# Mixture-of-experts output: rows added to the output by indirect DMAs, in place of gathers at the end

## The diff under test

Each scattered row grows from 256 to 260 words and carries its token number, both gates and its first expert's number. The places start out with zeros and numbers of spare rows behind the output, which the change appends to it. SyncE stores the sum of input and shared network as the base of the output. Per expert VectorE reads token numbers and weights from the loaded rows (`slots`), scales each evicted row tile, and GpSimd adds the three row tiles to the output by indirect DMAs (`add_rows`), one expert behind the other. The low part of the second layer's weights moves from GpSimd to VectorE. The tables `early` and `results`, the index arithmetic and the gathers are gone.

```diff
+                for e in range(E):
+                    part = dram["places"][e]
+                    sp.dma_start(part[0:(RT - 1) * P, :].rearrange("(r p) w -> p r w", p=P),
+                                 vacant[:, 0:RT - 1, :]).then_inc(g.places_clear, 16)
...
# SyncE, experts
+                def base(t):
+                    sp.wait_ge(s["y_ok"], t + 1)
+                    sp.dma_start(dram["out"][t * P:(t + 1) * P, :], g.x[:, t, :]).then_inc(base_out, 16)
...
+                        at(sp, q["slots_ok"], i, 2, par + 1)
                         carry(sp, g.sp_passed)
                         places(i * 2 + (par + 2), par)
-                    if not isinstance(i, int) or i + par > 0:
-                        store(i, par - 1)
...
-                store(LAST, 1)
-                for t in range(TT):
-                    sp.wait_ge(q["sum_ok"], TT + t + 1)
-                    sp.dma_start(dram["out"].rearrange("b (t p) d -> (b t) p d", p=P)[t], g.x[:, t, :]).then_inc(q["result_out"], 16)
# GpSimd
-                    at(pool, q["w2h_ok"], i, 2, e + 1)
-                    pool.tensor_tensor(down[p][1][:, :, :], down_raw[p][:, :, :], down[p][0][:, :, :].bitcast(F32),
-                                       ALU.subtract).then_inc(q["w2l_ok"], 1)
+
+                def add_rows(i, e):
+                    p = e % 2
+                    at(pool, q["scaled_ok"], i, 2 * RT, RT * (e + 1))
+                    at(pool, added[1 - p], i, 16 * RT, 16 * RT * (1 if e == 1 else 0))
+                    carry(pool, g.pool_passed)
+                    for r in range(RT):
+                        n = rows_of[r]
+                        pool.indirect_dma_start(dram["out"], bass.IndirectOffsetOnAxis(ap=target[p][0:n, r:r + 1], axis=0),
+                                                y[p][0:n, r, :], None, compute_op=ALU.add).then_inc(added[p], 16)
...
                 def one(i, par, left):
+                    if isinstance(i, int) and i + par == 0:
+                        pool.wait_ge(base_out, 16 * TT)
+                    else:
+                        add_rows(i, par - 1)
                     if left > 1:
                         low_of_w(i, par + 2)
...
-                    for t in range(TT):
-                        pool.indirect_dma_start(back[k][:, t, :], None, table,
-                                                bass.IndirectOffsetOnAxis(ap=g.gather[:, t, k:k + 1], axis=0)
-                                                ).then_inc(back_in[k][t], 16)
+                add_rows(LAST, 1)
+                for p in range(2):
+                    pool.wait_ge(added[p], 16 * RT * E // 2)
# VectorE
-                link(dve.tensor_reduce(rank[:, :, :], counts[:, :, :, 0:3], AX.X, ALU.add))
...
-                    link(dve.tensor_tensor(g.share[:, :, k], part2[:, :, 0], part2[:, :, 1], ALU.add))
...
+                def low_of_down(i, e):
+                    p = e % 2
+                    at(dve, q["w2h_ok"], i, 2, e + 1)
+                    dve.tensor_tensor(down[p][1][:, :, :], down_raw[p][:, :, :], down[p][0][:, :, :].bitcast(F32),
+                                      ALU.subtract).then_inc(q["w2l_ok"], 1)
+
+                def slots(i, e):
+                    p = e % 2
+                    at(dve, rows_in[p], i, 32, 32 * (e // 2 + 1))
+                    at(dve, added[p], i, 16 * RT, 16 * RT * (e // 2))
+                    dve.tensor_copy(target[p][:, :], rows[p][:, :, TOKEN])
+                    at(dve, q["slots_ok"], i, 2, e)
+                    dve.tensor_tensor(gain[:, :], rows[p][:, :, SHARE0], rows[p][:, :, SHARE1],
+                                      ALU.subtract).then_inc(q["gain_ok"], 1)
+                    at(dve, q["gain_ok"], i, 4, 2 * e + 1)
+                    dve.scalar_tensor_tensor(out=gain[:, :], in0=rows[p][:, :, FIRST], scalar=iota_f[:, bass.ds(i * 2 + e, 1)],
+                                             in1=gain[:, :], op0=ALU.is_equal, op1=ALU.mult).then_inc(q["gain_ok"], 1)
+                    at(dve, q["gain_ok"], i, 4, 2 * e + 2)
+                    dve.tensor_tensor(weight[p][:, :], rows[p][:, :, SHARE1], gain[:, :], ALU.add).then_inc(q["slots_ok"], 1)
+
                 def rows_out(i, par, which=range(RT)):
                     dve.wait_ge(b2_in, 16)
-                    at(dve, y_out[par], i, 32, 0)
-                    at(dve, y_early[par], i, 32, 0)
+                    at(dve, q["slots_ok"], i, 2, par + 1)
+                    at(dve, added[par], i, 16 * RT, 0)
                     for r in which:
...
+                        at(dve, q["y_ok"], i, 2 * RT, par * RT + r + 1)
+                        dve.tensor_scalar(y[par][0:n, r, :], y[par][0:n, r, :], weight[par][0:n, r:r + 1], None,
+                                          ALU.mult).then_inc(q["scaled_ok"], 1)
 
                 def one(i, par, left):
+                    if left > 0:
+                        low_of_down(i, par + 1)
+                        slots(i, par + 1)
                     if left > 1:
                         low_of_x(i, par + 2)
```

More of the change, by code:

```diff
@@ L39 @@
 GW = 2 * N - P
+ROW = D + 4
+TOKEN, SHARE0, SHARE1, FIRST = range(D, ROW)
+RT = -(-CAP // P)
 def wait_at(eng, sem, base, per, const, least=0):
@@ L1076, in stage_out @@
         gate_raw = m.sb("gate_raw", [P, KT, E])
-        zeros = m.sb("zeros", [P, CAP * D // P])
+        vacant = m.sb("vacant", [P, RT, ROW])
+        dump = m.sb("dump", [P, RT], mybir.dt.int32)
         stats, mv = m.sb("stats", [P, TT, 6]), m.sb("mv", [P, TT, 2])
         var, rstd, neghalf = m.sb("var", [P, TT]), m.sb("rstd", [P, TT]), m.sb("neghalf", [P, 1])
-        names = ("zeros_ok", "half_ok", "gate_in", "gateh_ok", "gatel_ok", "woh_ok", "wol_ok", "mixed",
+        names = ("zeros_ok", "dump_ok", "vacant_ok", "half_ok", "gate_in", "gateh_ok", "gatel_ok", "woh_ok", "wol_ok", "mixed",
                  "x_ok", "stats_ok", "mv_ok", "var_ok", "rstd_ok", "n3_ok", "turned", "nTh_ok", "nTl_ok", "sh1h_ok", "sh2h_ok",
@@ L1095, in _ @@
                 sp.dma_start(g.shb2[:, :], dram["sh2_b"][None, :].broadcast_to([P, D])).then_inc(g.shb2_in, 16)
-                sp.wait_ge(s["zeros_ok"], 1)
+                sp.wait_ge(s["vacant_ok"], 1)
                 for e in range(E):
-                    sp.dma_start(dram["places"][e, 0:CAP, :].rearrange("c d -> (c d)").rearrange("(p n) -> p n", p=P),
-                                 zeros[:, :]).then_inc(g.places_clear, 16)
-                sp.wait_ge(g.places_clear, 16 * E)
+                    part = dram["places"][e]
+                    sp.dma_start(part[0:(RT - 1) * P, :].rearrange("(r p) w -> p r w", p=P),
+                                 vacant[:, 0:RT - 1, :]).then_inc(g.places_clear, 16)
+                    sp.dma_start(part[(RT - 1) * P:CAP, :], vacant[0:CAP - (RT - 1) * P, RT - 1, :]).then_inc(g.places_clear, 16)
+                spare = dram["out"][TOK:TOK + CAP, :]
+                sp.dma_start(spare[0:(RT - 1) * P, :].rearrange("(r p) d -> p r d", p=P),
+                             vacant[:, 0:RT - 1, 0:D]).then_inc(g.places_clear, 16)
+                sp.dma_start(spare[(RT - 1) * P:CAP, :], vacant[0:CAP - (RT - 1) * P, RT - 1, 0:D]).then_inc(g.places_clear, 16)
+                sp.wait_ge(g.places_clear, 16 * 2 * (E + 1))
             @block.gpsimd
             def _(pool):
-                pool.memset(zeros[:, :], 0.0).then_inc(s["zeros_ok"], 1)
+                pool.memset(vacant[:, :, :], 0.0).then_inc(s["zeros_ok"], 1)
+                pool.iota(dump[:, :], pattern=[[P, RT]], base=TOK, channel_multiplier=1).then_inc(s["dump_ok"], 1)
+                pool.wait_ge(s["zeros_ok"], 1)
+                pool.wait_ge(s["dump_ok"], 1)
+                pool.tensor_copy(vacant[:, :, TOKEN], dump[:, :]).then_inc(s["vacant_ok"], 1)
                 pool.memset(neghalf[:, :], -0.5).then_inc(s["half_ok"], 1)
@@ L1236, in stage_ffn @@
         counts = m.sb("counts", [P, TT, 2, 4])
-        rank, kept, place, row, rowk, share, part2 = (m.sb(n, [P, TT, 2]) for n in
-                                                         ("rank", "kept", "place", "row", "rowk", "share", "part2"))
-        swap, stay = m.sb("swap", [P, TT]), m.sb("stay", [P, TT])
+        place = m.sb("place", [P, TT, 2])
+        token = m.sb("token", [P, TT], mybir.dt.int32)
         junk = [m.sb(f"junk{i}", [P, TOK + P]) for i in range(2)]
-        names = ("iota_ok", "tri_ok", "gated", "zT_ok", "z_turned", "blank_ok", "chain", "neg_ok", "own_ok", "own_turned", "hot_turned", "ownTh_ok",
+        names = ("iota_ok", "token_ok", "tags_ok", "tri_ok", "gated", "zT_ok", "z_turned", "blank_ok", "chain", "neg_ok", "own_ok", "own_turned", "hot_turned", "ownTh_ok",
                  "ownTl_ok", "hotT_ok", "picked", "ranked", "counts_ok",
@@ L1248, in stage_ffn @@
         me = Mem(nc, ctx, "exp")
-        RT = -(-CAP // P)
         HT = EH // P
@@ L1261, in stage_ffn @@
         b2 = g.lent[:, :].rearrange("p (e d) -> p e d", d=D)
```

(89 more changed lines are left out.)

## The program it belongs to

```python
# N = 1024 tokens of width C = 256, E = 8 experts, top K = 2, cap = 320
topk_w, topk_idx = jax.lax.top_k(probs, K)
topk_w = topk_w / jnp.clip(topk_w.sum(-1, keepdims=True), 1e-12)
pair_e, pair_w = topk_idx.reshape(-1), topk_w.reshape(-1)
pair_tok = jnp.repeat(jnp.arange(N), K)
assigned = pair_e[None, :] == jnp.arange(E)[:, None]
wmat = jnp.where(assigned, pair_w[None, :], -jnp.inf)
kept_w, kept_pair = jax.lax.top_k(wmat, cap)
kept_w = jnp.where(kept_w > -jnp.inf, kept_w, 0.0)
kept_tok = pair_tok[kept_pair]
xe = xf[kept_tok]
h = gelu(jnp.einsum('ecd,ehd->ech', xe, fc1_w) + fc1_b[:, None, :])
oe = jnp.einsum('ech,edh->ecd', h, fc2_w) + fc2_b[:, None, :]
contrib = oe * kept_w[..., None]
y = jnp.zeros((N, C)).at[kept_tok.reshape(-1)].add(contrib.reshape(-1, C))
sh = gelu(xf @ sh1_w.T + sh1_b) @ sh2_w.T + sh2_b
return x + sh + y        # ahead of this: a cross attention and a self attention
```

## Where the time went without the edit

| what | value |
|---|---|
| median of the runs (lowest to highest) | 742.13 us (741.77 to 743.72) |
| span of the profiled execution | 737.9 us |
| busy PE / DVE / ACT / POOL | 612.5 / 468.6 / 388.4 / 358.5 us |
| software DMA queue (indirect transfers) | 1536 packets, 4.20 MB |
| hardware DMA queue | 27296 packets, 72.66 MB |

### One profiled run, no edit

How to read it: one execution, slowest core, us unless ns; L and a number is a source line. 1 busy time by engine, 2 the same in 40 slices (tenths; PEclk the granted TensorE clock), 3 DMA queues, 4 the chain that set the end, 5 groups by cost and what they waited for, 6 DMA issues and landing times. The chain is left out here.

```text
span 737.9 us, 12360 instructions
## 1 busy us (share of the span) xinstructions
PE 612.5 (83%) x4078; PEld 535.0 (73%) x4078; DVE 468.6 (63%) x1101; ACT 388.4 (53%) x752; POOL 358.5 (49%) x280
## 2 busy tenths in 40 slices
PE   3799988988998856749899999996697699899970
PEld 1598967876897756738678888875694598799960
DVE  5746485577558436752489999998458588433333
ACT  3466644654663513222489999987314406166620
POOL 2677655674775323322244455533175274235545
PEclk9899999999999985969999999999898999999995
DMA  8253432241537870002111111201334012436435
GB/s 295 71 214 120 202 135 114 114 155 72 223 118 179 100 109 21 1 8 85 58 37 37 36 36 36 78 1 58 121 146 171 1 58 92 149 97 227 157 112 149
DMA packets 28870, 77.34 MB, mean 105 GB/s; under 512 B 3776, under 2 KB 15744, under 8 KB 23968
## 3 DMA queue, kind: packets, MB, share of 16 engines
q1 hardware_dynamic: 27296, 72.66, 30.9%
q0 software_dynamic: 1536, 4.20, 2.1%
HBM read 60.92 MB, written 15.93 MB: 104 GB/s over the span
## 5 line engine op out<-in xcount | busy, mean ns | idle before, releaser
L352 POOL TENSOR_TENSOR cross_cNl<-sets_rawN,cross_cNh 128x1024 fp32r<-128x1024 f32 x32 | 77.2, 2414 | 48.0 <-ACT cross_cNh L303 47.6
L427 DVE TENSOR_TENSOR cross_ptl<-cross_pT,cross_pth 128x512 fp32r<-128x512 f32 x64 | 44.1, 690 | 85.8 <-ACT cross_pth L317 85.6
L345 POOL TENSOR_TENSOR sets_cTl<-sets_rawT,sets_cTh 128x1024 fp32r<-128x1024 f32 x30 | 72.8, 2427 | 48.1 <-ACT sets_cTh L296 47.7
L77 PE MATMUL cross_pO<-cross_cNh,cross_pth 128*128 128x256 f32 x256 | 79.1, 309 | 11.4 <-DVE cross_ptl L427 11.4
L1001 POOL TENSOR_SCALAR all_lent<-all_lent,heads_recip 128x256 f32<-128x256 f32 x90 | 46.2, 527 | 79.9 <-DVE heads_recip L1040 79.9
L330 ACT ACTIVATE cross_prob<-cross_pS,cross_negmax 128x1024 f32<-128x1024 f32 x32 | 35.7, 1115 | 85.0 <-DVE cross_negmax L442 83.3
L79 PE MATMUL cross_pO<-cross_cNh,cross_ptl 128*128 128x256 f32 x256 | 73.6, 288 | 0.0
L78 PE MATMUL cross_pO<-cross_cNl,cross_pth 128*128 128x256 f32 x256 | 73.6, 287 | 0.0
L954 ACT ACTIVATE all_lent<-all_lent,heads_negmax 128x256 f32<-128x256 f32 x128 | 63.2, 498 | 0.1
L77 PEld LDWEIGHTS cross_pO<-cross_cNh,cross_pth 128*128 128x128 f32 x256 | 49.6, 194 | 14.7 <-DVE cross_ptl L427 13.1
L77 PE MATMUL cross_pS<-sets_cTh,cross_qh 128*128 128x512 f32 x128 | 53.4, 417 | 5.8 <-DVE cross_ql L383 5.8
(11 more groups left out here) (300 smaller groups left out, 1998.9 us busy)
## 6 DMA issues: line engine op xcount, KB each, us to landing
sets_rawT<-ctxT SPq DMA_DIRECT2D x16, 1024.0 KB, 6.6
sets_rawN<-ctxN SPq DMA_DIRECT2D x16, 1024.0 KB, 4.9
bias_table<-cr_table SPq DMA_DIRECT2D x1, 4096.0 KB, 47.0
at_room<-fc SPq DMA_DIRECT2D x8, 512.0 KB, 4.0
exp_down_raw<-fc SPq DMA_DIRECT2D x8, 512.0 KB, 5.1
heads_bias<-bias_table SPq DMA_DIRECT2D x8, 384.0 KB, 3.3
places<-out_zeros SPq DMA_DIRECT2D x8, 320.0 KB, 8.3
all_x<-Wqk SPq DMA_DIRECT2D x8, 256.0 KB, 3.2
```

What stands on the lines that cost most here:

```text
L77: pe.matmul(out, lhs[0], rhs[0], start=start, stop=False)
L345: pool.tensor_tensor(cT[i][1][:, :, cols], rawT[i][:, :, cols], cT[i][0][:, :, cols].bitcast(F32), ALU.subtract).then_inc(s["cTl_ok"], 1)
L352: pool.tensor_tensor(cN[i][1][:, rows, :], rawN[i][:, rows, :], cN[i][0][:, rows, :].bitcast(F32), ALU.subtract).then_inc(s["cNl_ok"], 1)
L427: dve.tensor_tensor(pt[u % 2][1][:, :, :], pT[u % 2][:, :, :], pt[u % 2][0][:, :, :].bitcast(F32), ALU.subtract).then_inc(s["ptl_ok"], 1)
```

## A guess before measuring

The prediction took the end as set by the index chain and the tail behind the experts, with a new ring through the experts' loop: 742.1 - 16.5 + 21 = 746.6; forecast 747 us, range 734 to 761.

## Measured

The edit cost 4.7% of the run time.

The kernel after takes 775.92 us (median; 773.8 to 780.5) against 741.95 us before: a ratio of 1.047, 95% interval 1.0446 to 1.0494. It is slower by 34 us, outside the range that was given.

A forecast was written before the change was run, and what follows sets the result against it.

The forecast's parts named there:

- the ring: Experts' loop: VectorE waits for expert e-2's adds ahead of evictions TensorE needs; about 11.8 us, six steps at 2.6 us extra.
- the clock: TensorE idling in the experts' loop would lose its higher granted clock, as once before; some 5 us more.
- 16.5 us saved: Removals: about 4.5 us from the index chain after the shared network, about 12 us from the end behind the experts.
- eviction and scaling, to the start of the first add: Ring's first term, from the end of a second layer: VectorE evicts and scales, 1.0 us.
- issue of three adds: GpSimd issues an expert's three adds in the ring, 3.8 us.
- landing behind the last issue: Ring term: adds land 3.5 us after issue, as an add must also read its target.
- slots and low part, to the eviction: VectorE in the ring, after landing: four small operations 0.8 us, low part of the next rows 0.82 us.
- eviction of the first row tile: VectorE's eviction in the ring, needed by TensorE's third row tile, 0.43 us.
- third row tile: TensorE's last term in the ring, behind that eviction, 1.4 us.
- the price of an issue: GpSimd issuing an add: 0.97 us each with a gap of 0.3 us, 3.8 us for three.
- Dropping the index computation: After the shared network: removing VectorE's gather indices, during which TensorE idles 3.55 us, gives about 4.5 us back, with the clock.
- The tail behind expert 6: Kernel's end: two groups of three adds, about 8.5 us per expert, replace gathers, sum and store; saves about 12 us.

## Looking back

### Why the prediction was wrong

**Outright.** The kernel became 34 us slower (775.92 against 741.95 us) because VectorE waits for the adds of expert e-2 before it reads expert e's row numbers and weights (its slots), and this wait stands ahead of the eviction of the first row tile of expert e-1, whose buffer TensorE needs for the third. Adds, landing, slots and eviction so became a ring of 15.4 us per expert where TensorE had needed 9.16 us. With nothing but that wait moved behind the evictions, the kernel took 754.85 us: 21 us back. A second cause, apart from it, is a late load of expert 2's rows in the first step: with that load and the work it waits for put earlier, and nothing else, 766.5 us, 9.4 us back. With both, 747.69 us, 6 us above the kernel before.

**The direction and the mechanism were right, the size of the ring was not.** The prediction named this ring and put it at 11.8 us, six steps at 2.6 us over before and 5 us for the clock, 21 us in all; with 16.5 us saved it added 4.5 us. The spans of the two traces differ by 38.3 us, 34 us more: 16.5 us of that are the six steps (37.5 us and not 21), 10.3 us the first step, 3.9 us the stretch ahead of the experts, and 3.8 us a tail that shrank less; 0.6 us go the other way. The ring term by term, from one step:

| term of the ring | predicted, us | measured, us |
|---|---|---|
| eviction and scaling, to the start of the first add | 1.0 | 1.68 |
| issue of three adds | 3.8 | 6.69 |
| landing behind the last issue | 3.5 | 1.64 |
| slots and low part, to the eviction | 1.62 | 2.07 |
| eviction of the first row tile | 0.43 | 0.47 |
| third row tile | 1.4 | 2.86 |
| sum | 11.8 | 15.4 |

**The failed step was the price of an issue.** Three issues were put at 3.8 us, from a scatter that only writes, 0.97 us; VectorE worked beside that too, but for the most part on operands from PSUM. They took 6.69 us: 2.9 us more in each of six steps, 17 us. An adding transfer takes 1.56 us to issue, and the first of three 3.1 us, because VectorE then runs two operations of 2.7 us on the low parts. Both were shown by a run: with plain writes in place of the adds the two later issues fell to 0.96 and 0.90 us and the kernel to 761.94 us; with one of the two VectorE operations moved elsewhere, the first add fell to about 2.0 us, the step from 15.4 to 14.3 us and the kernel to 771.49 us.

The traces also show how the first add is lengthened: it is held until an operation of VectorE ends, and not slowed in proportion. In the kernel after, every first add beside the two operations started about 0.9 us behind the start of the first and ended 1.44 to 1.50 us behind the end of the second; with one operation moved away, 1.43 to 1.50 us behind the end of the one left; and with the wait moved behind the evictions, where it started 0.06 to 0.38 us behind the start of the first, 1.42 to 1.51 us behind the end of the first, so that it took 2.55 to 2.85 us beside the same two operations. With plain writes it was 0.86 us behind the end of the second. The Trainium skill, on the page "SBUF — State Buffer" in the section "Who interferes with whom", says that VectorE and GpSimd share a pair of SBUF ports that one of them holds for a whole instruction, and that a `tensor_tensor` with both inputs in SBUF contends with GpSimd's reads; an add that is held until VectorE's operation ends fits that. It infers, though, that making descriptors is not held up by a `tensor_tensor`; here the issue of an indirect add was, from 1.56 to 3.1 us, and the measurement decides. As the issue also reads its row numbers from SBUF, no run here tells whether that read or the descriptors were held.

**The landing was taken too long.** Predicted were 3.5 us behind the end of the issue, as an add must also read its target; it was 1.64 us. Adding cost little there: from the start of its issue the transfer took 3.05 us with the add and 2.34 us without, and less the issue itself 1.62 and 1.44 us. This error took 11 us off in six steps, so that the ring came out less wrong than the price of an issue would have made it.

**The clock was foreseen, but too small.** The price was 5 us. TensorE idles 4.82 us in a step, and the third row tile behind it runs with its matmuls 0.21 us apart instead of 0.12, so it takes 2.86 us to its eviction. The kernel before took 1.57 us for the same, from the line below to the eviction at 709.82 us, so the clock cost 1.29 us in each of six steps, 7.7 us; the other 0.17 us is a tile that was put at 1.4 us. The granted clock over a step (680.5 to 695.9 us) was 0.83, where it had been 1.00 in the same loop before (665 to 674 us); that is the lower of its two levels (1.2 GHz against 2.4) for part of the step.

```profile
708.25 0.28 PE L77 MATMUL ffn_pY<-at_oTl,at_oTh 128*64 128x256 f32 x1
```

**Two smaller terms.** Eviction and scaling to the first add took 1.68 and not 1.0 us, 0.75 us of it between the release of GpSimd and the start of the issue. The slots and the low part took 2.07 and not 1.62 us: the first of the slots' operations took 0.76 us, to 691.31 us, where GpSimd's subtraction had run to 691.27 us, and 0.17 us at 752.31 us, where GpSimd ran none.

**Left out: the first step.** The prediction put the low part of the second layer's weights, which moved from GpSimd to VectorE, at nothing. Before, GpSimd made it for expert 0 at 594 us. After, VectorE makes it at 647.88 us, behind its other work; SyncE waits for it before it loads the next weights, then stores four tiles of the base, and asks for expert 2's rows only at 651.68 us. TensorE idled 7.18 us and ran at a granted clock of 0.59 behind it (656 to 665 us), and the stretch to the first expert's third eviction grew by 10.3 us.

**The savings were about right.** Dropping the index computation, during which TensorE had idled, forecast at 4.5 us, brought 5.1 us between the transposes of experts 0 and 1. The tail behind expert 6 was to shrink by 12 us; it shrank by 8.2 us, from 28.1 to 19.85 us, since two groups of adds follow each other, each with about 5.2 us of issues where 3.8 us were forecast.

**What stays open.** The stretch ahead of the experts ended 3.9 us later in this trace, which no run took apart; VectorE's copies of gates and numbers and the larger clearing of the places lie there. In the other kernels of this study the same point came at 631.5 to 633.0 us, so part of the 3.9 us varies. Moving the wait left steps of 11.9 us and not 9.16: TensorE then waited for rows whose load waits for the moved slots, 8.7 us in five steps, at a granted clock of 0.94. What those steps would be without that wait is not shown. A further buffer for rows, targets and weights wasn't tried.

### What to carry to other kernels

When work that stood at the end is spread into a loop, draw the round trip that its buffers make: which engine waits for whose completion, and what stands behind that wait in the same in-order queue. A wait for a transfer costs most where an eviction stands behind it that another engine needs; here moving it to the end of the step was worth 21 us, though not all of the loss. Price a transfer's issue by the same kind of transfer with the same neighbours, and look at what an engine's moved operation used to release early.

### What the runs showed of the hardware

- An indirect add of 128 rows of 1 KB took 1.56 us of GpSimd to issue, the same transfer as a plain write 0.96 us; from the issue's start to the landing the third of a group (64 rows) took 3.05 us with the add and 2.34 us without, of which the issue was 1.43 and 0.90 us.
- An indirect add that began while VectorE subtracted two fp32 tiles in SBUF was held until a subtraction ended, and took about 1.44 us from there: 3.1 us where it began 0.9 us behind the first of two and ended behind the second, 2.55 to 2.85 us where it began within 0.4 us of the first and ended behind that one, about 2.0 us with one only, 1.56 us with none. First the kernel after (698.06 + 1.21 = 699.27 us, the add ends at 700.72 us), then the kernel with the wait moved (676.93 + 1.48 = 678.41 us, the add ends at 679.86 us):

```profile
696.66 1.48 DVE L1751 TENSOR_TENSOR at_oTh<-at_room,at_oTh 128x1280 fp32r<-128x1280 f32 x1
...
697.56 3.16 POOL L1396 DMA_INDIRECT out<-ffn_junk,exp_target  x1 [6.29 <-DVE ffn_junk L1785]
...
698.06 1.21 DVE L1757 TENSOR_TENSOR at_oTl<-exp_down_raw,at_oTl 128x1024 fp32r<-128x1024 f32 x1
```

```profile
676.93 1.48 DVE L1751 TENSOR_TENSOR at_oTh<-ffn_h_raw,at_oTh 128x1280 fp32r<-128x1280 f32 x1
...
677.31 2.55 POOL L1396 DMA_INDIRECT out<-ffn_junk,exp_target  x1 [2.48 <-DVE ffn_junk L1785]
```

- It goes the other way too: with the wait moved, VectorE's scaling of one row tile, 0.35 us by itself, took 2.50 us beside GpSimd's subtraction and ended 0.16 us behind it (675.00 and 674.84 us). The timeline of that kernel:

```profile
672.05 2.79 POOL L1385 TENSOR_TENSOR at_oTl<-at_room,at_oTl 128x1024 fp32r<-128x1024 f32 x1
672.50 2.50 DVE L1785 TENSOR_SCALAR ffn_junk<-ffn_junk,exp_weight 128x256 f32<-128x256 f32 x1
...
675.36 0.35 DVE L1785 TENSOR_SCALAR ffn_junk<-ffn_junk,exp_weight 128x256 f32<-128x256 f32 x1
```
